# The block-diagonal q of an attention stage: VectorE's masked product or DMA writes into cleared buffers

## The edit

VectorE no longer multiplies `qm` with a mask. GpSimd clears both buffers once, ahead of its loads of slabs 7 and 8, and for each tile and half SyncE issues 16 DMAs that copy `qm` (8 partitions of 256 bytes each) onto the diagonal blocks of `qe`: 512 DMAs in all. They stand in SyncE's queue among the stores. `prep` of a tile waits until both halves of the tile before have landed, since it overwrites `qm`. The two loads of the mask go away.

```diff
--- before.py
+++ after.py
@@ gpsimd, behind the last wq load
+                g.wait_ge(s_wqr.h, NQP)
+                for hf in range(2):
+                    s_qz.inc(g.memset(QE[hf], 0.0))
                 load_w(7)
                 load_w(8)
@@ sync
-                    if k == NA - 20:
-                        sy.wait_ge(s_ve.h, 4)
-                        s_c2.inc(sy.dma_start(m["dmask0"], dmask_h.ap()), 16)
-                sy.wait_ge(s_qe.h, T)
-                s_c2.inc(sy.dma_start(m["dmask"], dmask_h.ap()), 16)
-                for k in range(NA, NB - 6):
-                    store_z(k)
...
+                def spread(a, hf):
+                    sy.wait_ge(s_qm.h, 2 * a + hf + 1)
+                    if a >= 1:
+                        sy.wait_ge(s_s.h, 8 * (a - 1) + 4 * hf + 4)
+                    for j in range(16):
+                        s_qx[hf].inc(sy.dma_start(QE[hf][j:128:16, 128 * j:128 * j + 128],
+                                                  QM[hf][j:128:16, :]), 16)
+
+                sy.wait_ge(s_qz.h, 2)
+                spread(0, 0)
+                spread(0, 1)
+                to_spread = [(a, hf) for a in range(1, T) for hf in range(2)]
+                for k in range(NA, NB):
+                    while to_spread and done_step(k) > 8 * (to_spread[0][0] - 1) + 4 * to_spread[0][1] + 3:
+                        spread(*to_spread.pop(0))
...
                     store_z(k)
@@ tensor, scores
-                        te.wait_ge(s_qx.h, 2 * a + hf + 1)
+                        te.wait_ge(s_qx[hf].h, 256 * (a + 1))
@@ vector, prep
-                    put(v.scalar_tensor_tensor(QM[0], q_, low_, m["tq0"], ALU.mult, ALU.add))
-                    put(v.scalar_tensor_tensor(QM[1], q_, high_, m["tq1"], ALU.mult, ALU.add))
-
-                def expand(a, hf):
-                    own()
-                    if a == 1 and hf == 0:
-                        v.wait_ge(s_c2.h, 32)
                     if a >= 1:
-                        v.wait_ge(s_s.h, 8 * (a - 1) + 4 * hf + 4)
-                    s_qx.inc(v.tensor_tensor(
-                        QE[hf].rearrange("p (j d) -> p j d", j=16),
-                        QM[hf].unsqueeze(1).to_broadcast([128, 16, 128]),
-                        m["dmask" if a else "dmask0"].rearrange("p (j d) -> p j d", j=16),
-                        ALU.mult))
+                        v.wait_ge(s_qx[0].h, 256 * a)
+                        v.wait_ge(s_qx[1].h, 256 * a)
+                    s_qm.inc(v.scalar_tensor_tensor(QM[0], q_, low_, m["tq0"], ALU.mult, ALU.add))
+                    s_qm.inc(v.scalar_tensor_tensor(QM[1], q_, high_, m["tq1"], ALU.mult, ALU.add))
@@ vector, the loop over tiles
-                    if a >= 1:
-                        expand(a, 1)
...
-                    if a + 1 < T:
-                        expand(a + 1, 0)
```

More of the change, by code:

```diff
@@ L200, in build_program @@
     idf_h = nc.inline_tensor(eye, "c_idf")
-    dm = (p[:, None] % 16 == np.arange(16)[None, :]).astype(np.float32)
-    dmask_h = nc.inline_tensor(bf(np.repeat(dm, 128, axis=1)), "c_dmask")
     low = (p % 32 < 16).astype(np.float32)
@@ L244, in build_program @@
         b1 = place(regT, ("qe0", 2048, BF16), ("qe1", 2048, BF16), ("p0", 2048, BF16),
-                   ("p1", 2048, BF16), ("dmask", 2048, BF16), ("vm0", 512, BF16),
+                   ("p1", 2048, BF16), ("vm0", 512, BF16),
                    ("vm1", 512, BF16), ("e0", 128, F32), ("ou0", 128, F32))
@@ L254, in build_program @@
         b1 = place(b1, ("e1", 128, F32), ("ou1", 128, F32), ("rc", 64, F32))
-        place(b1, ("dmask0", 2048, BF16))
         b1 = place(b1, ("sq", 2048, BF16))
@@ L341, in build_program @@
         s_q = mk("s_q"); s_qe = mk("s_qe"); s_vq = mk("s_vq"); s_ve = mk("s_ve")
-        s_c2 = mk("s_c2"); s_pz = mk("s_pz")
-        s_km = mk("s_km"); s_vm = mk("s_vm"); s_qx = mk("s_qx"); s_s = mk("s_s")
+        s_qz = mk("s_qz"); s_pz = mk("s_pz")
+        s_qm = mk("s_qm")
+        s_km = mk("s_km"); s_vm = mk("s_vm"); s_qx = [mk(f"s_qx{i}") for i in range(2)]; s_s = mk("s_s")
         s_ex = mk("s_ex"); s_nd = mk("s_nd"); s_xt = mk("s_xt"); s_tr = mk("s_tr")
@@ L500, in _ @@
                                                bk_d.unsqueeze(0).to_broadcast([128, 128])), 16)
-                    if k == NA - 20:
-                        sy.wait_ge(s_ve.h, 4)
-                        s_c2.inc(sy.dma_start(m["dmask0"], dmask_h.ap()), 16)
-                sy.wait_ge(s_qe.h, T)
-                s_c2.inc(sy.dma_start(m["dmask"], dmask_h.ap()), 16)
-                for k in range(NA, NB - 6):
-                    store_z(k)
[L508 to L512, removed]
+                def spread(a, hf):
[12 more added lines that the diff above has]
+                        spread(*to_spread.pop(0))
+                    if k == NB - 3:
+                        assert not to_spread
+                        sy.wait_ge(s_vm.h, 2 * T)
+                        s_c3.inc(sy.dma_start(m["iota"], iota_h.ap()), 16)
+                        s_c3.inc(sy.dma_start(m["rbb"], rb_d.unsqueeze(0).to_broadcast([128, 15])), 16)
+                        s_c3.inc(sy.dma_start(m["emi"], em_d.unsqueeze(0).to_broadcast([128, 15])), 16)
+                    store_z(k)
+                for k in range(NB, NJOB):
                     if k in STORE:
@@ L1037, in _ @@
                         v.wait_ge(s_ve.h, 4)
-                        v.wait_ge(s_c2.h, 16)
                         prep(0)
-                    if t >= 14:
-                        expand(0, t - 14)
                 v.wait_ge(s_qe.h, T)
```

## The computation

```python
q = einsum('bsD,Ddh->bsdh', x, Wq) + bq          # 32 heads of 128 per token
k = (einsum('bsD,Ddh->bsdh', x, Wk) + bk)[..., 0]
v = (einsum('bsD,Ddh->bsdh', x, Wv) + bv)[..., 0]
scores = einsum('bsdh,bse->bsde', q, k) / sqrt(128)   # summed over heads: q enters as its sum
o = einsum('bsde,bse->bsd', softmax(scores), v)       # per token a 128 x 128 softmax
x = layernorm(x + broadcast(o over the 32 heads))
# then: base GEMM 4096 x 4096 + bias, router (15 logits, top 8), LoRA of 8 experts of rank 16
x = layernorm(x + base_out + lora)
```

## Where the time went without the edit

| what | value |
|---|---|
| median of 3 runs | 1264.46 us |
| profiled execution | 1252.52 us, span of its slowest core 1251.0 us |
| granted TensorE clock, mean of each core | 0.991 to 0.995 |
| PE, DVE, ACT busy over the span | 95%, 65%, 35% |
| 522 to 714 us (tiles 0 to 7): PE / DVE / ACT busy, DMA | 189.27 / 142.64 / 140.08 us of 192, 0.13 |
| 714 to 908 us (tiles 8 to 15): PE / DVE / ACT busy, DMA | 187.08 / 153.11 / 137.42 us of 194, 0.25 |
| expansion of q on DVE (L1009) | 32 times, mean 1220 ns, 39.0 us |
| products that read qe (L644) | first at 521.8 us, last at 905.4 us |

### One profiled run, no edit

One profiled execution on the slowest core, in us unless ns is written; L12 is line 12 of the kernel. 1 busy time (PEld: TensorE's weight loads), 2 busy tenths in 40 slices (PEclk: granted clock), 3 DMA queues, 4 the chain that ended last, 5 costly groups with the idle time before them and its releaser, 6 DMA issues.

```text
span 1251.0 us, 27291 instructions; the slowest of 8 cores (1244.0 to 1251.0 us)
## 1 busy us (share of the span) xinstructions
PE 1186.9 (95%) x10236; PEld 899.0 (72%) x10236; DVE 808.8 (65%) x1239; ACT 443.5 (35%) x721; POOL 218.9 (17%) x326
## 2 busy tenths in 40 slices
PE   2799999999999999999999999999999999999996
PEld 1677878888888888766666666667688975555553
DVE  0800025959595964677778887887655534889994
ACT  0011011111111100277777676767711100546755
POOL 5000101111120120000100100100010012566661
PEclk9899999999999999999999999999999999999998
DMA  9999999999999995000220130400474045667975
GB/s 138 169 171 169 141 166 169 151 167 170 174 167 171 179 168 87 20 14 14 45 53 13 31 63 14 81 14 14 82 121 80 13 77 127 214 234 226 323 262 202
DMA packets 80865, 153.13 MB, mean 122 GB/s; under 512 B 13536, under 2 KB 40416, under 8 KB 78560
## 3 DMA queue, kind: packets, MB, share of 16 engines
q0 software_dynamic: 26160, 89.26, 45.1%
q1 hardware_dynamic: 54576, 62.12, 16.7%
HBM read 193.41 MB, written 47.19 MB: 192 GB/s over the span
## 4 chain that ended last, share of the span: by engine, by line
PE 52%; DMA 23%; DVE 13%; issue 8%; POOL 2%; ACT 0%; DVEq 0%; ACTq 0%; SPq 0%; POOLq 0%
PE pF L586 26%; DMA wqs<-wq 14%; PE pF L757 5%; DVE wqk L971 5%; PE pS L629 5%; DMA xT<-xt 4%; PE pN L660 3%; DMA z<-za 3%; PE pS L644 3%; PE pF L581 2%; DVE wr L955 2%; PE pM L778 2%; PE pN L778 2%; DVE sq L1094 1%; DMA w<-wt 1%
## 5 line engine op out<-in xcount | busy, mean ns | idle before, releaser
L586 PE MATMUL pF<-w,xT 128*128 128x256 bf16 x6656 | 777.3, 274 | 33.4 <-DMA w<-wt 13.4
L586 PEld LDWEIGHTS pF<-w,xT 128*128 128x128 bf16 x6656 | 639.3, 98 | 151.5 <-issue 73.4
L852 ACT ACTIVATE p<-pS 128x1024 bf16<-128x1024 f32 x256 | 248.2, 1021 | 155.0 <-PE pS L644 154.6
L971 DVE TENSOR_REDUCE wqk<-wqs 128x64 bf16<-128x2048 bf16 x64 | 143.9, 2279 | 169.4 <-DMA wqs<-wq 169.4
L832 ACT ACTIVATE za<-pF 128x256 bf16<-128x256 f32 x112 | 42.9, 383 | 360.8 <-PE pF L586 346.0
L955 DVE TENSOR_REDUCE wr<-w 128x64 bf16<-128x2048 bf16 x44 | 160.1, 3658 | 1.5 <-DVE w L946 0.8
L757 PE MATMUL pF<-w,xT 128*128 128x512 bf16 x512 | 125.8, 379 | 4.4 <-DMA w<-wt 4.4
L479 POOL TENSOR_TENSOR row<-tm,row 128x512 bf16<-128x512 f32 x96 | 110.9, 1156 | 90.7 <-DVE tm L1256 83.7
L757 PEld LDWEIGHTS pF<-w,xT 128*128 128x128 bf16 x512 | 49.9, 98 | 60.3 <-issue 5.8
L55 POOL DMA_DIRECT2D wqs<-wq x64 | 34.1, 534 | 250.6 <-DVE wqk L971 245.4
L1263 DVE BATCH_NORM_STATS2 bn<-row 128x6 f32<-128x512 bf16 x96 | 66.3, 691 | 9.6 <-POOL row L479 8.3
(11 more groups left out here) (124 smaller groups left out, 899.9 us busy)
## 6 DMA issues: line engine op xcount, KB each, us to landing
w<-wt POOLq DMA_DIRECT2D x64, 512.0 KB, 15.5
wqs<-wq POOLq DMA_DIRECT2D x64, 512.0 KB, 10.9
y<-y SPq DMA_DIRECT2D x80, 256.0 KB, 5.5
xT<-xt POOLq DMA_DIRECT2D x15, 1024.0 KB, 86.1
y<-yo SPq DMA_DIRECT2D x48, 256.0 KB, 3.3
z<-za SPq DMA_DIRECT2D x112, 64.0 KB, 9.1
row<-z SPq DMA_DIRECT2D x16, 448.0 KB, 5.4
z<-zo SPq DMA_DIRECT2D x96, 64.0 KB, 1.5
```

The lines of the kernel that those rows point to most:

```text
L586: ins = te.matmul(out[:, 0:HW], xT[:, t, c, :], W[SLOT[h]][:, c, :], start=(c == 0), stop=(kind == "z" and c == NCH - 1))
L852: s_ex.inc(sc.activation(PB[n % 2][:, x * 1024:x * 1024 + 1024], pS[x], AF.Exp, scale=SCALE_Q))
L971: s_wqr.inc(v.reduce_sum(wqk[:, c, 64 * half:64 * half + 64], src, axis=AX.X))
```

## On the chip

Run time went up by 2.2%.

The changed kernel takes 1294.12 us (median of 4 runs) where the kernel before takes 1264.99 us beside it: 1.0223 times as long, 95% interval 1.0195 to 1.0251. On another chip the same change measured 1.0277 (1.0259 to 1.0296). One of the four runs, at 1400 us, had one die at a granted clock of 0.88 and counts in no ratio; the median of the other three is 1293.37 us.

The account below looks back on a forecast made before the run. The prediction took TensorE to bound the kernel in the attention; minus 8, plus 4, plus 14 and plus 1 made plus 11 us on 1264.5, rounded down a little to 1272 us, range 1254 to 1302.

Parts of the forecast that it names:

- TensorE bounds the attention: In the attention, TensorE is busy 376 of 386 us, so of VectorE's 39 us relief only eight waits count.
- The eight waits for the extraction: TensorE's 9.5 us of waits for VectorE in the attention would go, giving about 9 us at most, summed as minus 8.
- Sixteen issues at 0.37 us: SyncE's 16 writes for each half take 6 us plus 1.5 us to land, within the buffer's about 12 us free.
- at 0.6 us the time would near 1300 us: If SyncE's issues are spaced nearer 0.6 us, every tile stalls by 2 us or more and the time nears 1300.
- A late preparation: VectorE's new wait in the preparation delays fold and extraction, costing 0 to 1 us in some seven tiles, 4 us in all.
- The four tiles with slab loads: While slabs 9 to 12 load, writes land in 9.1 us, costing TensorE 3 to 4 us a tile, 14 us in all.
- The start loses 1 us: The start of the attention may lose 1 us.

## Afterwards

### Why the prediction was right in its direction and too small by a factor of four

The forecast was 1272 us, 7.5 us more than before, within 1254 to 1302; the kernel took 1294.1 us, 29 us more. That it is slower, and that the tiles with slab loads are where it loses most, was right. The steps:

- **TensorE bounds the attention, so only waits of TensorE count.** Right. VectorE was relieved of 39 us and of these none came back; its waits for TensorE's transposes rose from 24.7 to 41.1 us.
- **The eight waits for the extraction would go, 8 us gained.** Wrong, and 0 came of it. They stood at 9.5 us before, and at 11.1 us after; with 8 writes a half in place of 16, where next to nothing else is lost, they were still 10.2 to 11.9 us. The chain that ends in them begins at a division that waits for TensorE's transpose, and holds the squares and the weight sum, but no masked product. The product nearest to it stood ahead of that division, where VectorE had time to spare (it waited 1.28 us there before). The chain at the end of tile 7 before (core 3), from that product on, then after (core 1):

```profile
702.89 1.22 DVE L1009 TENSOR_TENSOR qe<-qm,dmask 128x2048 bf16<-128x2048 bf16 x1
705.38 0.56 DVE L1065 RECIPROCAL rc<-pM 128x64 f32<-128x64 f32 x1 [1.28 <-PE pM L676]
...
715.38 0.34 DVE L1049 TENSOR_SCALAR e<-pN,sel 128x128 f32<-128x128 f32 x1
```

```profile
731.58 0.56 DVE L1065 RECIPROCAL rc<-pM 128x64 f32<-128x64 f32 x1 [1.48 <-PE pM L688]
...
738.32 3.68 DVE L967 TENSOR_REDUCE wr<-w 128x64 bf16<-128x2048 bf16 x1
...
741.93 0.34 DVE L1049 TENSOR_SCALAR e<-pN,sel 128x128 f32<-128x128 f32 x1
...
743.77 0.40 PE L672 MATMUL pN<-p,vm 128*32 128x512 bf16 x4 [1.29 <-DVE e L1053]
```

  From the division to the next extraction it takes 10.4 us; before it was 10.0.
- **Sixteen issues at 0.37 us take 6 us, so the products find their q in time.** Wrong, the spacing is two thirds longer: a write of 8 partitions takes SyncE 0.58 us, 0.62 us with the gap, and a half 9.9 us of the 12. The 0.37 us came from other shapes of DMA. This is the step that cost most, since it left about 2 us for the landing. The forecast did say that at 0.6 us the time would near 1300 us, but by a loss of 2 us in every tile, and that is not how it came: the twelve tiles without slab loads lost 7.6 us in all.
- **A late preparation costs 0 to 1 us in some seven tiles, 4 us in all.** About right in size. With a second pair of qm buffers, so that the preparation waits for the writes of two tiles earlier, the twelve tiles without slab loads lost 4.6 us in place of 9.5.
- **The four tiles with slab loads lose 14 us.** The size was right, 14.9 us on one chip and 18.9 on the other, by luck, for the way was not. The forecast put the landing beside a load at 9.1 us and had the delay run through preparation, fold and extraction. The landing took 4.8 us (median), about half of that, behind an issue of 9.9 us in place of 6. With the second pair of qm buffers the delays of the preparation vanished (VectorE's waits for the writes fell from about 55 to 3 us), those four tiles still lost 19.8 us, and the attention took 408 us against 411. TensorE waits for q itself, 20.7 us in 15 waits, and comes back at a lower clock (0.65 granted for 4.4 us after one of them).
- **The start loses 1 us.** Mis-sized: 5.9 us at the median and up to 11.6. About 4 us are the wait for the first writes, a half's issue of 9.9 us with nothing else ready: TensorE waited 4.8 us for them. The rest was not seen: the clearing stands ahead of the load of slab 7 and waits for the last sum of wq, so the slab was issued 14 to 26 us later by core. With the clearing moved behind the loads the start was 62 us on every core, instead of up to 70, against 58.2 before the change. The whole kernel hardly changed, 1.027 against 1.028 times before.

The main cause of the outcome: the writes of a half occupy SyncE's queue for 9.9 of the 12 us in which its buffer is free, and in the four tiles where a slab of weights loads they land some 5 us after their issue instead of 1.1 us, so TensorE waits for q. Each side was taken away alone. With the slab loads cut to an eighth, those tiles lost nothing and the kernel took 1.0115 times the time before in place of 1.0277. With 8 writes a half in place of 16 and the full loads, it took 1.0033 times; there they landed as late (5.2 us), but a half was issued in 5 us.

The 8 writes also brought the loss of the other twelve tiles from 9.5 to 0.3 us and that of the start to nothing (58.2 us), so these hang on the writes of a half too. Left open are how much of this is the number of writes and how much the rows, which that run halves together; what the twelve tiles lose beside the preparation's share; and the 2.7 us that the kernel after loses ahead of the merged projection.

### What to carry to other kernels

Before a strided write is handed to a DMA queue, multiply the number of DMAs by the time of one issue and hold it against the time in which the buffer is free: here 16 x 0.62 us of 12 us, for 2 KB each, in place of a product of 1.2 us on an engine that had time. Look next at what loads in that time: a landing that takes 1.1 us alone took about 5 us beside a weight load, and that is where the little slack went. And an engine's relief was worth nothing here, since it counts only if the work taken off stands between its last wait for the bounding engine and that engine's wait for it.

### What the runs showed of the hardware that was not expected

- SyncE's issue of a copy between SBUF buffers with a partition step of 16 took 577 ns, where a store of 128 partitions took 0.32 us. With 16 partitions at a step of 8 it was 574 ns. The Trainium skill, "DMA: Bandwidth & Descriptors", section "Why a DMA increments its semaphore by 16 and not by 1", says that for a DMA on fewer than 16 DMA engines the issuing sequencer writes the rest of the increment itself. The traces agree: a copy of 8 partitions shows nine increments of its semaphore, one of 16 partitions sixteen. A cost of that did not show in these two medians. What makes the issue long, the step, the SBUF source or the shape, was not tried.
- GpSimd's small copy of `vm` (128 x 64) rose from a mean of 241 ns to 774 ns though the copy is the same. One took 2.35 us beside VectorE's fold of 2.29 us, whose place in time the change had moved. TensorE had no wait for it.

```profile
753.87 2.29 DVE L1082 TENSOR_TENSOR xT<-xT,qk 128x4096 bf16<-128x4096 bf16 x1 [0.17 <-DVE qk L1077]
753.91 2.35 POOL L447 COPY vm<-vT 128x64 bf16<-128x64 bf16 x1 [11.42 <-PE pN L672]
```
